# Reordered way to the first scan, weights in smaller pieces, a normalisation shared by two engines, and TensorE multiplying zeros at the start

**Profiler page.** The page is one execution under the profiler, slowest core; times in us unless marked ns, Lnnn a source line. Parts: engine busy times, 40 slices in busy tenths (PEclk is TensorE's granted clock), DMA queues, the critical chain, the costliest instruction groups (busy, mean ns, idle before and its releaser), DMA issues.

```text
span 805.4 us, 8254 instructions
## 1 busy us (share of the span) xinstructions
PE 648.7 (81%) x2906; PEld 333.0 (41%) x2906; DVE 680.0 (84%) x498; ACT 602.5 (75%) x1066; POOL 241.6 (30%) x149
## 2 busy tenths in 40 slices
PE   5874569588978699999786799987857998765967
PEld 4631134344524167454341366542212654321736
DVE  2424664969999999999999998999999999999780
ACT  1565676787987698989786969979786878693453
POOL 0106101031254945243194912407910023000020
PEclk9985779898989799999999999999786999895979
DMA  8330325145264615062737060171515241614001
GB/s 294 123 127 30 118 79 225 62 147 193 91 251 168 224 58 177 1 240 70 273 98 256 31 226 10 42 247 39 196 68 167 96 140 47 240 50 160 1 0 53
DMA packets 39433, 103.07 MB, mean 128 GB/s; under 512 B 4000, under 2 KB 12960, under 8 KB 38880
## 3 DMA queue, kind: packets, MB, share of 16 engines
q1 hardware_dynamic: 36832, 94.40, 32.0%
q10 hardware_dynamic: 2560, 8.14, 4.5%
HBM read 23.08 MB, written 4.19 MB: 34 GB/s over the span
## 4 chain that ended last, share of the span: by engine, by line
PE 30%; issue 18%; ACT 15%; DVE 13%; DMA 6%; POOL 5%; ACTq 0%; POOLq 0%; DVEq 0%
DVE G L1136 11%; PE Y L1285 8%; ACT G L1016 7%; DMA XI<-XI 5%; PE MB L1309 5%; PE MB L1252 5%; PE MB L1211 2%; PE MB L1230 2%; ACT XN L844 2%; POOL MS L803 2%; ACT XI L936 2%; POOL LV L774 2%; PE MB L1171 2%; PE MB L1305 1%; PE MB L1307 1%
## 5 line engine op out<-in xcount | busy, mean ns | idle before, releaser
L1016 ACT ACTIVATE G<-RD,COL 128x1024 f32<-128x1024 f32 (+1 forms) x288 | 279.6, 1042 | 97.1 <-PE Y L1285 93.3
L1136 DVE TENSOR_TENSOR_SCAN G<-G,STT,RV 128x1024 f32<-128x1024 f32 (+1 forms) x160 | 312.9, 2016 | 9.9 <-ACT G L1016 9.9
L1136 DVE TENSOR_TENSOR_SCAN G<-G,RV 128x1024 f32<-128x1024 f32 (+1 forms) x128 | 269.2, 2159 | 10.0 <-DMA RV<-DW 7.2
L1285 PE MATMUL Y<-G,RW 128*32 128x512 f32 x1024 | 144.1, 675 | 64.2 <-DVE G L1136 57.8
L766 POOL TENSOR_SCALAR LV<-LV 128x4 f32<-128x4 f32 x19 | 19.0, 999 | 384.9 <-ACT XN L844 384.9
L1252 PE MATMUL MB<-XI,DIAG 128*64 128x512 f32 x248 | 73.6, 728 | 33.3 <-DMA XI<-XI 33.3
L1285 PEld LDWEIGHTS Y<-G,RW 128*32 128x32 f32 x1024 | 28.3, 116 | 150.4 <-DVE G L1136 85.7
L796 POOL TENSOR_SCALAR X<-X,LV 128x256 f32<-128x256 f32 x32 | 86.7, 2721 | 0.8
L774 POOL TENSOR_TENSOR LV<-LV,HALF 128x4 f32<-128x4 f32 x24 | 47.4, 1974 | 75.9 <-DVE LV L1091 74.3
L1211 PE MATMUL MB<-MT,XF 128*128 128x256 f32 x256 | 62.9, 389 | 7.2 <-ACT XF L864 7.2
L1230 PE MATMUL MB<-XT,WI 128*128 128x512 f32 x128 | 64.4, 633 | 0.5 <-ACT XT L864 0.5
(11 more groups left out here) (84 smaller groups left out, 739.4 us busy)
## 6 DMA issues: line engine op xcount, KB each, us to landing
RD<-DW SPq DMA_DIRECT2D x60, 512.0 KB, 3.6
RV<-DW SPq DMA_DIRECT2D x60, 512.0 KB, 5.5
W<-in_w SPq DMA_DIRECT2D x48, 256.5 KB, 3.3
XI<-XI ACTq DMA_DIRECT2D x30, 256.5 KB, 5.7
X<-in_x SPq DMA_DIRECT2D x8, 512.0 KB, 6.1
out<-X SPq DMA_DIRECT2D x8, 512.0 KB, 3.0
G<-in_w SPq DMA_DIRECT2D x2, 1026.0 KB, 9.5
RV<-in_w SPq DMA_DIRECT2D x2, 1026.0 KB, 15.4
```

Source lines behind the costliest of these rows:

```text
L1016: eng.activation(G[:, i % NG, t0:t1], RD[:, q, t0:t1], ACT.Exp, scale=NAC[:, states(i):states(i) + 1]).then_inc(sems["exp"])
L1136: eng.tensor_tensor_scan(g, g, RV[:, (4 * k + q) % NR, t0:t1], STT[:, idx:idx + 1] if goes_on else 0.0, ALU.mult, ALU.add).then_inc(sems[" ...
L1285: ins = eng.matmul(Y[32 * q:32 * q + 32, 512 * h:512 * h + 512], RW[:, states(i + o), :], G[:, (i + o) % NG, 512 * h:512 * h + 512], start ...
```

**Timings so far.**

| | before |
|---|---|
| median of 3 executions | 806.93 us (806.24 to 808.1) |
| the profiled execution's own time | 807.28 us |
| its span in the trace | 805.4 us |
| VectorE (DVE) busy | 680.0 us, 84% |
| TensorE (PE) busy | 648.7 us, 81% |
| ScalarE (ACT) busy | 602.5 us, 75% |
| GpSimd (POOL) busy | 241.6 us, 30% |
| VectorE busy from 200 to 600 us | 390.2 of 400 us |
| VectorE busy from 60 to 100 us | 22.0 of 40 us |
| first scan begins | 57.34 us |

**Computes.**

```python
x = x + 0.5 * ffn(layernorm(x), W1, b1, W2, b2)      # linear: h1 = xg @ W1 + b1; h2 = h1 @ W2 + b2
x = x + ssm(layernorm(x))
x = x + 0.5 * ffn(layernorm(x), W1, b1, W2, b2)
# ssm: 512 channels, 16 states each
xz = x @ Wi.T + bi                                   # x_in, z
u  = silu(causal_conv4(x_in) + conv_b)
dt = softplus(x_in[..., :32] @ Wdt.T + bdt)
h  = h * exp(dt * A) + dt * B * u                    # over the tokens
out = (einsum(h, C) * silu(z)) @ Wo.T + bo + x * Dv.mean()
```

**Modification.** The first two groups' weights are loaded in four transfers of two pieces each instead of two of four. TensorE multiplies a tile of zeros three times before it has weights. In `half` the projection and the convolution's input come ahead of the path to `dt`, and the second half's `dt` and its copies are placed later. `norm(1)` is finished after `half(0, 0)`. In the 19 norms that are not `early`, GpSimd applies scale and offset to two of the four tiles. Several places in `PLAN` move.

```diff
-PLAN = {..., "x1": (0, 2), "first1": (0, 3), "ln1": (2, 0), "merge0": (2, 5),
-        "merge1": (1, 4), "outs3": (0, 14), "skips": (3, 10)}
+PLAN = {..., "x1": (0, 0), "first1": (0, 1), "ln1": (2, 1), "merge0": (2, 6),
+        "merge1": (0, 14), "outs3": (1, 4), "skips": (3, 11)}
+HREST = 2, 0, 3
+WARM = 3
...
 def made(stage, c):
-    return ("v" if early(c) or stage == "norm" else "") + stage
+    return ("v" if early(c) else "") + stage
+
+def normed(c):
+    return ("vnorm",) if early(c) else ("norm", "vnorm")
...
         for part in ("var", "rstd", "sr", "off"):
             do(part if part == "rstd" else made(part, c), c)
+        if not early(c):
+            do("norm", c)
         for _ in range(0 if early(c) else WAIT):
             yield 0
...
     def half(k, hf):
-        do("xdm", 0, hf)
-        do("xd", 0, hf)
         if hf == 0:
             do("halo", k)
         do("xim", k, hf)
-        yield 1
-        do("dm", k, hf)
-        do("dtr", k, hf)
         do("xi", k, hf)
         if hf:
             do("sh", k)
         yield 1
+        do("xdm", 0, hf)
+        do("xd", 0, hf)
+        yield 1
+        do("dm", k, hf)
+        do("dtr", k, hf)
         do("dte", k, hf)
         do("dtl", k, hf)
-        yield 0
+        yield 1
         do("um", k, hf)
-        do("dt", k, hf)
-        for q in range(4):
-            do("repd", k, q, hf)
-        yield 0
+        if hf == 0:
+            do("dt", k, hf)
+            for q in range(4):
+                do("repd", k, q, hf)
+            yield 0
         do("silu", k, hf)
         do("u", k, hf)
         do("expset", k, hf)
-        yield 0
+        if hf:
+            for _ in range(HREST[0]):
+                yield 0
+            do("dt", k, hf)
+            for q in range(4):
+                do("repd", k, q, hf)
+        for _ in range(HREST[2] if hf else 1):
+            yield 0
         do("w", k, hf)
...
-    for n in (0, 4):
+    for n in (0, 2, 4, 6):
         do("wh", 0, n)
...
     next(c)
-    run(b)
     for _ in range(5):
         next(second)
     next(c)
     run(c)
     a = half(0, 0)
-    next(a)
-    next(a)
+    for _ in range(4):
+        next(a)
     next(second)
-    next(a)
-    next(a)
+    run(a)
+    run(b)
     run(second)
     next(late)
     next(late)
-    run(a)
...
+        if i == 4:
+            until("xtc", 3, 1)
...
+                if stage == "calm":
+                    eng.memset(ZS[:, 0, 0:512], 0.0).then_inc(sems["calm"])
...
+                elif stage == "norm":                       # GpSimd
+                    c, = a
+                    _, _, _, v, lv, xn = tokens(c)
+                    e.wait_ge("off", c)
+                    for i in (2, 3):
+                        ins = eng.tensor_scalar(xn[:, i, :], v[:, i, :], lv[:, 3, i:i + 1], lv[:, 4, i:i + 1],
+                                                ALU.mult, ALU.add)
+                    ins.then_inc(sems["norm"])
...
-                    for i in range(4):                      # VectorE, vnorm
+                    for i in range(4 if early(c) else 2):
...
+                if stage == "warm":                         # TensorE
+                    e.wait_ge("calm")
+                    for i in range(WARM):
+                        ins = eng.matmul(Y[:, 0:512], ZS[:, 0, 0:128], ZS[:, 0, 0:512], start=True, stop=True)
+                    ins.then_inc(sems["warm"])
```

More of the change, by code:

```diff
@@ L57 @@
 PLAN = {"outs": (0, 2), "back0": (0, 11), "back1": (1, 1), "x0": (0, 0), "first0": (0, 10), "front0": (0, 1),
-        "x1": (0, 2), "first1": (0, 3), "front1": (0, 10), "ln0": (1, 1), "ln1": (2, 0), "merge0": (2, 5),
-        "merge1": (1, 4), "outs3": (0, 14), "skips": (3, 10)}
+        "x1": (0, 0), "first1": (0, 1), "front1": (0, 10), "ln0": (1, 1), "ln1": (2, 1), "merge0": (2, 6),
+        "merge1": (0, 14), "outs3": (1, 4), "skips": (3, 11)}
 DTS, PROJ = -21, -25
 SENDS, LATE = {9: (0, 1), 12: (2,), 14: (3,)}, {14: (0, 1, 2), 15: (3,)}
+HREST = 2, 0, 3
+WARM = 3
 REST = 4
@@ L237, in norm @@
         if c >= 6:
-            yield from after((made("norm", c - 6), c - 6))
+            yield from after(("vnorm", c - 6))
         while len(order) >= 2 and free(order[-2]) not in placed:
@@ L246, in norm @@
         yield 0
+        for _ in range(2 if c == 3 else 0):
+            yield 0
         for part in ("var", "rstd", "sr", "off"):
             do(part if part == "rstd" else made(part, c), c)
+        if not early(c):
+            do("norm", c)
         for _ in range(0 if early(c) else WAIT):
@@ L482, in schedule @@
         do("wa", n)
-    for stage in ("ones", "half", "b2q", "topc", "nae"):
+    for stage in ("ones", "half", "calm", "warm", "b2q", "topc", "nae"):
         do(stage)
@@ L490, in schedule @@
         do(stage)
-    for _ in range(5):
+    for _ in range(4):
         next(first)
     run(a)
+    next(first)
     run(first)
@@ L514, in schedule @@
     next(late)
-    run(a)
     for i in range(LEAD):
         do("exp", i)
+    next(late)
+    next(late)
     needs[late] = 0
@@ L709, in do @@
                     g, c = a
-                    dst = heads[g][:, 513 * c:513 * (c + 4)].rearrange("p (k n) -> p k n", n=513)
-                    eng.dma_start(dst, w[g].rearrange("(p k) n -> p k n", k=8)[:, c:c + 4, :]
+                    dst = heads[g][:, 513 * c:513 * (c + 2)].rearrange("p (k n) -> p k n", n=513)
+                    eng.dma_start(dst, w[g].rearrange("(p k) n -> p k n", k=8)[:, c:c + 2, :]
                                   ).then_inc(sems[DMA["wh"](g, c)], 16)
@@ L755, in do @@
             def do(stage, *a):
-                if stage == "ones":
+                if stage == "calm":
+                    eng.memset(ZS[:, 0, 0:512], 0.0).then_inc(sems["calm"])
+                elif stage == "ones":
                     eng.memset(ONES[:, :], 1.0).then_inc(sems["ones"])
@@ L772, in do @@
                     if c >= 6:
-                        e.wait_ge(made("norm", c - 6), c - 6)
+                        for part in normed(c - 6):
+                            e.wait_ge(part, c - 6)
                     eng.tensor_tensor(lv[:, 3, :], lv[:, 1, :], HALF[:, :], ALU.pow).then_inc(sems["rstd"])
@@ L790, in do @@
                     e.wait_ge(made("sr", c), c)
-                    e.wait_ge(made("norm", c), c)
+                    for part in normed(c):
+                        e.wait_ge(part, c)
                     eng.tensor_scalar(lv[:, 5, :], lv[:, 3, :], DM[:, 0:1], 1.0, ALU.mult, ALU.add)
@@ L885, in do @@
                     e.wait_ge("fm", *a)
-                    e.wait_ge(made("norm", 6 * it + 4 * ph + hf), 6 * it + 4 * ph + hf)
+                    for part in normed(6 * it + 4 * ph + hf):
+                        e.wait_ge(part, 6 * it + 4 * ph + hf)
                     if ph:
@@ L1153, in do @@
             def do(stage, *a):
-                if stage == "dvm":
+                if stage == "warm":
[3 more added lines that the diff above has]
+                    ins.then_inc(sems["warm"])
+                elif stage == "dvm":
                     e.wait_ge("col")
@@ L1165, in do @@
                     if g < 2:
-                        e.wait_ge("wh", g, c // 4 * 4)
+                        e.wait_ge("wh", g, c // 2 * 2)
                     else:
```

**Forecast.** It took the opening's chain of waits and the long run of scans, with VectorE busy 390.2 of 400 us, as the bounds: 806.9 - 8.3 - 12 + 5 = 791.6 us, stated as 791.5 us, range 780 to 803 us.

**Effect.** Faster: a run takes 2.4% less time than it did.

| | before | after |
|---|---|---|
| median | 806.59 us (806.1 to 808.1, 4 runs) | 787.38 us (786.19 to 788.75, 4 runs) |
| ratio | | 0.9759, 95% interval 0.9735 to 0.9784 |
| span of the profiled execution | 805.4 us | 786.9 us |
| first scan begins | 57.34 us | 49.63 us |
| first scan over 1024 tokens begins | 141.16 us | 123.47 us |

The kernel became 19.2 us faster. These are lines of the page after; its columns are as in the page before.

A forecast was written before the change was run, and what follows sets the result against it.

The forecast's parts named there:

- 8.3 us for the opening: Opening up to the first scan: 4.3 us from zeros and smaller weight pieces, perhaps 4 us from convolution and deferred `norm(1)`.
- 7 us net for the shared norms: Scans: two fewer VectorE applications per norm save about 12 us where VectorE is full; 5 us taken back for waits.
- First scan from 57.34 to about 49 us: Opening: the first scan should move this far through an earlier, faster first merge and earlier convolution matmuls.
- Weights in smaller pieces and zeros: First merge: zeros save 2.3 us of its matmuls, smaller pieces start it about 2 us sooner; 4.3 us counted.
- The rest of the chain: Opening behind the merge: convolution matmuls placed first and the deferred `norm(1)` give perhaps 4 us more.
- Idle stretches of VectorE up to 160 us should mostly move along: VectorE up to 160 us: idle stretches come from waits between engines and mostly move with the first scan.
- Shared norms, 12 us saved and 5 us lost: 19 norms: 0.69 us each, 13 us, about 12 where VectorE is full; 5 us back for offset and transpose waits.
- GpSimd's share would end some 6 us after the offsets: Norms beside scans: GpSimd needs about 3 us a tile, so its share ends that late; VectorE needed 1.38 us.
- In norms that follow each other closely the second did wait longer: Closely following norms, as at 321.92 us: the second would wait longer for GpSimd's offsets; part of the 5 us loss.
- The feared 30 us of TensorE stalls: Strongest counter-case: late GpSimd shares stall TensorE before `red`, 1.6 us per norm, ending near 817 us; slower had chance 0.09.
- The zeros were taken as sure: First merge: TensorE warmed on zeros should save 2.3 us, as the second merge takes 7.10 us against 9.41 us.

**Why the forecast of the total held, and where its split was wrong.**

The main cause of the measured gain is the new order of the work on the way to the first full-length scan (over 1024 tokens). With that order put back alone the kernel took 802.77 us, a ratio of 0.9944 against 0.9759: 14.9 of about 19.4 us. With the order of the second half's stages put back alone it took 798.05 us, ratio 0.9891: 10.6 us of it are the second half's, and 4.3 us by difference the first half's (known to about 3 us). In the changed kernel VectorE sits 3.01 us in front of the second half's `dt`; with the whole order put back it sits 12.83 us there, as before the change, and with the second half's alone 12.84 us.

The forecast was 791.5 us, from 8.3 us for the opening and 7 us net for the shared norms; 787.38 us was measured, inside its range and 4.1 us lower. Its steps:

- **First scan from 57.34 to about 49 us: held, but not by the terms as sized.** It began at 49.63 us. Weights in smaller pieces and zeros were counted as 4.3 us. The first ScalarE read of the merge moved by 2.2 us, from 21.03 to 18.84 us, and only some 1.5 us of that are theirs: the merge began 1.1 us earlier and its 32 matmuls took 9.06 instead of 9.41 us. The other 0.7 us come from the first norm's transposes, which the diff put inside the merge. The rest of the chain, counted as 4 us, gave 5.5 us: from VectorE's norm of the state-space layer to the first scan 23.07 us became 17.56 us, because the convolution's input now stands ahead of the `dt` path and the second norm's transposes no longer stand ahead of the merge behind them. Part of it is TensorE's clock: before, it idled 2.04 us ahead of the convolution's 16 matmuls and ran them in 5.01 us, with a granted clock of 0.50 from 46 to 48 us; after, they took 3.65 us at 1.00.
- **"Idle stretches of VectorE up to 160 us should mostly move along": failed, and this is the step that missed most.** One of them, 12.83 us in front of the second half's `dt`, was itself removed down to 3.01 us. The diff reordered exactly that path: the copy of the normalised tokens got ahead of decay factors that wait for a reduction, the convolution's input got ahead of `dt`, and two more scans were placed ahead of the wait. With that part put back the wait was 12.84 us again, although the first scan was early, so it does not move along. The lead grew from 7.7 us at the first scan to 17.7 us at the first full scan, 10 us that the sum put at nothing. The first scan is a poor mark in the other direction too: in the trace with the old places in `PLAN` alone put back it began 2.35 us sooner than in the changed kernel, and the first full scan only 0.42 us sooner, as TensorE's granted clock fell to 0.50 just behind the first scan.
- **Shared norms, 12 us saved and 5 us lost: over-sized.** The saving was 7.9 us over 16 norms in the run of scans, not 11 us (16 x 0.69), since the two applications take 0.91 us where four took 1.38 us. They take 0.73 us while GpSimd is idle (seen with the second half's order put back, at 79.18 us), so most of the excess over half of 1.38 us comes where GpSimd works on its two at the same time. Against it stood 3.1 us more waiting for GpSimd's offsets and 2.0 us in slightly longer scans. With all four tiles of every norm back on VectorE, and nothing else changed, the kernel took 792.01 us, ratio 0.9814, so sharing is worth about 4.4 us with the new slots (the moved places in `PLAN`), with an interval of about 1 to 8 us. But sharing and new slots together, the traces give only 0.8 us behind the first full scan (575.8 + 88.4 us before, 573.5 + 89.9 us after). Why the unshared kernel is slower there than the kernel before (577.9 + 89.9 us) was not settled; equal code varied by 3 us between traces.
- **GpSimd's share would end some 6 us after the offsets: too long.** Two tiles beside scans mostly took 3.3 us (5.3 us in two norms), not 6. The forecast had taken the price of a tile from another operation of the same shape, which needs 1.21 us with VectorE idle; a tile of the normalisation needs 0.63 us. In norms that follow each other closely the second did wait longer, as forecast, 2.18 us instead of 1.68 us. The feared 30 us of TensorE stalls did not come: in the run of full-length scans VectorE waited 3.3 us for decay factors before and 3.7 us after.
- **The zeros were taken as sure.** They saved 2.8 us, 1.1 us or nothing of the first 24 matmuls, by whether TensorE's granted clock fell; without them the kernel took 789.93 us, ratio 0.9774, not told apart from 0.9759.

That the sum came out near the time is luck. It rests on two misses of opposite sign: 9.4 us too little in the opening (8.3 us counted, 17.7 us measured), and 6.2 us too much in the shared norms, counted together with the moved slots (7 us counted, 0.8 us measured).

The Trainium skill, Perfetto Trace Analysis, Optimizing Scalar/DVE Operations, says that GpSimd and VectorE share a read port of SBUF and that moving work between the two might not help. By that rule the sharing gives less than its tiles. The trace agrees: 7.9 us less work, and 5.1 us given back, 2.0 us of it in longer scans and 3.1 us in waiting. It also shows both engines slower side by side: GpSimd's two tiles take 1.26 us with VectorE idle but for its own two, and 3.3 us beside scans. How much of this the port is, no run here separates.

**What to carry to other kernels.**

When a change reorders two stretches, follow each engine's program order through both: an idle stretch behind the first milestone moves along only if the diff leaves its own path alone. In a fixed order, ask of every long wait of the bounding engine which instruction it stands in front of, and what stands ahead of that instruction's inputs on the other engines; here that one wait was worth more than 38 instructions taken off the busiest engine. Price a split row by a row of the new length, taken while the helper works beside it, and the helper's share by the same operation and not only by the same shape.

**What the runs showed of the hardware.**

- TensorE's clock fell at the start of real work in some executions and not in others, with the same instructions before it: zeros from 1.4 to 6.8 us, then 2.08 idle us and a granted clock of 0.51 from 10 to 13 us (9 matmuls), or 1.56 idle us and 1.00 (15 matmuls). Of the six traces with zeros, the two that kept the clock had 1.41 and 1.56 idle us ahead of the merge, and the four that lost it had 2.08, 2.26, 2.58 and 3.48 us; no run changes this time alone. Without the zeros the granted clock reads 1.00 there too, yet TensorE did 9 matmuls in those 3 us, after 3.04 idle us: a granted clock of 1.00 does not mean that the matmuls run at full speed. The Trainium skill, TensorE: Matmul & The Clock Gate, Part 1, says that a TensorE that was idle runs at 1.2 GHz until it has been busy for a while. The matmuls' rate agrees, 9 against 15; the granted clock alone would not show it.
- An idle TensorE makes the next path dearer. Before, it idled 10.4 us up to 67.3 us and 3.64 us more in front of the four matmuls to `XD`; its granted clock was 0.50 from 60 to 78 us, and these matmuls took 3.62 us. After, it idled 6.24 us and the clock fell to 0.50 as well (59 to 64 us), but then it worked with no gap above 0.21 us, the clock was back at 1.00 from 65 us, and the same matmuls took 1.90 us. Part of what the new order won is this.
- GpSimd's operations, tiny ones and tiles alike, take some 2.5 to 3 times as long beside VectorE's scans. GpSimd's timeline after:

```profile
147.39 1.26 POOL L817 TENSOR_SCALAR XN<-X,LV 128x256 f32<-128x256 f32 x2
...
294.34 2.97 POOL L800 TENSOR_TENSOR LV<-LV,HALF 128x4 f32<-128x4 f32 x1
...
299.13 3.30 POOL L817 TENSOR_SCALAR XN<-X,LV 128x256 f32<-128x256 f32 x2
...
302.80 1.01 POOL L800 TENSOR_TENSOR LV<-LV,HALF 128x4 f32<-128x4 f32 x1
```

VectorE ran scans from 287.46 to 298.75 us and from 299.89 to 302.23 us; beside the first and the last of these rows it did nothing but its own two tiles. The same 128x4 operation takes 2.97 us or 1.01 us, and two tiles 3.30 us or 1.26 us, while the scans beside them grew only from 2296 to 2304 ns. Yet the long waits for offsets are not made of slow operations, since a waiting VectorE runs no scans: 14.5 of the 20.5 us lie in four norms (6.26, 3.77, 2.18 and 2.26 us) in which this 128x4 operation took 1.01 to 1.03 us.
